# Combining expert outputs: plain gathers and two VectorE additions instead of adding gathers

## What was changed

All eight indirect loads of a block are plain loads into `got`, which holds both experts' rows and has three buffers. VectorE makes two additions a block, the first expert's rows in one tile and the second's in the next. With tiles numbered from 0 and n the largest number of tiles that the block can need, the first addition stands behind VectorE's work of tile n + 5 and the second behind that of tile n + 6 (before, the only one behind tile n + 4). The waits for stored tiles are counted for each of the three store semaphores by itself, so a block waits for no tile past the last that it needs (at least one on each semaphore), where before the number was rounded up to whole groups of three.

```diff
-ADD_LAG = 3
+ADD_LAG = 5
+N_GOT = 3
...
-         "group_no": N_GROUPS, "dump_row": N_TILES}
+         "ring_no": N_TILES, "dump_row": N_TILES}
...
-        got = [sb(f"got{i}", [P, SUB, D]) for i in range(2)]
+        got = [sb(f"got{i}", [P, TOP_K, SUB, D]) for i in range(N_GOT)]
...
             def gather(b):
-                stored = pool.value_load(need_u[0:1, b:b + 1], min_val=16, max_val=N_GROUPS * 16)
                 for k in range(NBUF):
+                    stored = pool.value_load(need_u[0:1, b, k:k + 1], min_val=16, max_val=N_GROUPS * 16)
                     pool.wait_ge(s[f"stored{k}"], stored)
                     pool.nop(nofuse=True)
-                after(pool, "combined", b - 1, alone=True)
-                for j in range(SUB):
-                    nc.gpsimd.indirect_dma_start(
-                        got[b % 2][:, j, :], None, rows_out,
-                        bass.IndirectOffsetOnAxis(ap=slots[:, b, 1, j:j + 1], axis=0)).then_inc(s[f"got1_{b % 2}"], 16)
-                for j in range(SUB):
-                    nc.gpsimd.indirect_dma_start(
-                        xres[:, b * SUB + j, :], None, rows_out,
-                        bass.IndirectOffsetOnAxis(ap=slots[:, b, 0, j:j + 1], axis=0),
-                        compute_op=ALU.add).then_inc(s[f"got0_{b % 2}"], 16)
+                after(pool, "combined", b - N_GOT + 1, alone=True)
+                for k in range(TOP_K):
+                    for j in range(SUB):
+                        nc.gpsimd.indirect_dma_start(
+                            got[b % N_GOT][:, k, j, :], None, rows_out,
+                            bass.IndirectOffsetOnAxis(ap=slots[:, b, k, j:j + 1], axis=0)).then_inc(s[f"got{k}_{b % N_GOT}"], 16)
...
-            link(nc.vector.tensor_tensor(need_g[:], group_no[0:1, :].unsqueeze(1).to_broadcast([1, NB, N_GROUPS]),
-                                         until.unsqueeze(2).to_broadcast([1, NB, N_GROUPS]), ALU.is_lt))
+            link(nc.vector.tensor_tensor(need_g[:], ring_no[0:1].unsqueeze(1).to_broadcast([1, NB, NBUF, N_GROUPS]),
+                                         until.unsqueeze(2).unsqueeze(3).to_broadcast([1, NB, NBUF, N_GROUPS]), ALU.is_lt))
             link(nc.vector.tensor_reduce(need_s[:], need_g[:], AX_X, ALU.add))
-            nc.vector.tensor_scalar(need_u[:], need_s[:], 16.0, None, ALU.mult).then_inc(s["need_ready"], 1)
+            nc.vector.tensor_scalar(need_u[:], need_s[:], 16.0, 16.0, ALU.mult, ALU.max).then_inc(s["need_ready"], 1)
...
-            def add(b):
-
-                after(dve, f"got1_{b % 2}", fills(b, 2) * (SUB * 16), alone=True)
-                after(dve, f"got0_{b % 2}", fills(b, 2) * (SUB * 16), alone=True)
-                nc.vector.tensor_tensor(batch(xres, b), batch(xres, b), got[b % 2][:], ALU.add
-                                        ).then_inc(s["combined"], 1)
+            def add(b, k):
+
+                after(dve, f"got{k}_{b % N_GOT}", fills(b, N_GOT) * (SUB * 16), alone=True)
+                after(dve, "added", b + 1 if k else 0)
+                nc.vector.tensor_tensor(batch(xres, b), batch(xres, b), got[b % N_GOT][:, k], ALU.add
+                                        ).then_inc(s["combined" if k else "added"], 1)
...
+                if first_add(t) is not None:
+                    add(first_add(t), 0)
                 if second_add(t) is not None:
-                    add(second_add(t))
+                    add(second_add(t), 1)
...
-        "group_no": rows(np.arange(N_GROUPS) * NBUF),
+        "ring_no": rows(np.arange(N_TILES).reshape(N_GROUPS, NBUF).T.reshape(-1)),
```

More of the change, by code:

```diff
@@ L106, in build @@
         tile_no = part(table_sb, TABLE, "tile_no")
-        group_no = part(table_sb, TABLE, "group_no")
+        ring_no = part(table_sb, TABLE, "ring_no").rearrange("p (k g) -> p k g", k=NBUF)
         dump_row = part(table_sb, TABLE, "dump_row")
@@ L160, in build @@
         texp = sb("texp", [1, N_TILES], U32)
-        need_g = sb("need_g", [1, NB, N_GROUPS])
-        need_s = sb("need_s", [1, NB])
-        need_u = sb("need_u", [1, NB], U32)
+        need_g = sb("need_g", [1, NB, NBUF, N_GROUPS])
+        need_s = sb("need_s", [1, NB, NBUF])
+        need_u = sb("need_u", [1, NB, NBUF], U32)
         attention = ExitStack()
@@ L246, in build @@
             h_psum h_silu h_high h_low y_psum yT_saved yo_tr yo_ready stored0 stored1 stored2
-            clear_in got0_0 got0_1 got1_0 got1_1 combined out_in""".split()
+            clear_in got0_0 got0_1 got0_2 got1_0 got1_1 got1_2 added combined out_in""".split()
         s = {n: sem(n) for n in names}
```

## What the kernel has to compute

```python
x = x + attention(layernorm(x))                  # 16 x 512 x 128, float32
xn = layernorm(x)
probs = softmax(xn @ gate_w.T)                   # 8 experts
top_v, top_i = top_k(probs, 2)
for e in range(8):
    h = silu(xn @ w1[e] + b1[e])                 # 128 -> 512
    y = h @ w2[e] + b2[e]                        # 512 -> 128
    out = out + y * comb_w[..., e:e + 1]         # the token's weight for e, or 0
return x + out
```

## The kernel as it stood

| | |
|---|---|
| time, median of 3 runs | 630.72 us (628.04 to 633.94) |
| the profiled execution's own time | 626.53 us |
| span of the profile | 624.7 us |
| TensorE busy | 529.6 us (85%) |
| VectorE busy | 463.8 us (74%) |
| GpSimd busy | 373.4 us (60%) |
| ScalarE busy | 297.3 us (48%) |

### One profiled run, no edit

How to read it: one execution, slowest core, us unless ns; L and a number is a source line. 1 busy time by engine, 2 the same in 40 slices (tenths; PEclk the granted TensorE clock), 3 DMA queues, 4 the chain that set the end, 5 groups by cost and what they waited for, 6 DMA issues and landing times.

```text
span 624.7 us, 10647 instructions
## 1 busy us (share of the span) xinstructions
PE 529.6 (85%) x2977; PEld 427.5 (68%) x2977; DVE 463.8 (74%) x1391; ACT 297.3 (48%) x658; POOL 373.4 (60%) x318
## 2 busy tenths in 40 slices
PE   2999899999999999985208999999997999999910
PEld 2778687777777787764206888888885878878800
DVE  6567989888888878876525788888986788878810
ACT  2434333333333323221203777777775677767710
POOL 3333377777667766777750000188848888887885
PEclk9999999999999989995556999999999899999965
DMA  8425777757766610011176676789998899999643
GB/s 295 132 67 177 293 277 286 289 205 289 275 256 257 259 43 28 32 42 45 50 257 218 214 264 236 260 286 293 310 287 262 252 291 313 302 311 291 193 92 63
DMA packets 66826, 134.21 MB, mean 215 GB/s; under 512 B 8144, under 2 KB 26704, under 8 KB 61648
## 3 DMA queue, kind: packets, MB, share of 16 engines
q1 hardware_dynamic: 51408, 116.22, 51.5%
q0 software_dynamic: 15360, 17.32, 12.4%
HBM read 29.82 MB, written 62.54 MB: 148 GB/s over the span
## 4 chain that ended last, share of the span: by engine, by line
PE 65%; DVE 9%; issue 8%; POOL 7%; DMA 6%; ACT 2%; SPq 1%; POOLq 1%; DVEq 0%; ACTq 0%
PE conv L418 5%; PE qp L482 4%; PE rows L413 4%; PE qp L418 4%; PE conv L420 4%; PE conv L419 4%; PE qp L481 4%; PE qp L420 4%; PE qp L419 4%; POOL xres L758 4%; PE kvp L418 3%; PE kvp L420 3%; PE kvp L419 3%; PE kv L442 3%; PE gate_wo L470 3%
## 5 line engine op out<-in xcount | busy, mean ns | idle before, releaser
L717 POOL DMA_INDIRECT rows_in<-yrow,slots x128 | 124.3, 971 | 53.5 <-issue 32.6
L754 POOL DMA_INDIRECT got<-rows_out,slots x64 | 66.3, 1036 | 105.8 <-DMA rows_out<-yo 86.7
L758 POOL DMA_INDIRECT xres<-rows_out,slots x64 | 104.8, 1638 | 19.5 <-issue 18.9
L1064 DVE TENSOR_TENSOR hl<-hf,hh 128x512 fp32r<-128x512 f32 x156 | 108.5, 695 | 5.4
L687 ACT ACTIVATE hf<-qp,wst 128x512 f32<-128x512 f32 x104 | 72.2, 695 | 46.8 <-PE qp L420 38.2
L1062 DVE CAST hh<-hf 128x512 fp32r<-128x512 f32 x156 | 70.6, 453 | 28.1 <-ACT hf L687 26.6
L612 ACT ACTIVATE yrow<-xres,nb,rs 128x128 f32<-128x128 f32 x64 | 26.4, 482 | 55.6 <-DVE nb L932 55.6
L418 PE MATMUL qp<-xT_h,wst 128*128 128x512 f32 x104 | 45.7, 440 | 2.2 <-DVE xT_l L1032 1.6
L739 POOL TENSOR_TENSOR rs<-ve,half 128x8 f32<-128x8 f32 x20 | 35.9, 1795 | 18.9 <-DVE ve L809 17.6
L687 ACT ACTIVATE hf<-kvp,wst 128x512 f32<-128x512 f32 x52 | 36.1, 694 | 21.9 <-PE kvp L420 20.4
L673 ACT ACTIVATE yo<-gate_wo,wv 128x128 f32<-128x128 f32 x156 | 44.3, 373 | 0.8 <-PE gate_wo L413 0.7
(11 more groups left out here) (182 smaller groups left out, 1487.6 us busy)
## 6 DMA issues: line engine op xcount, KB each, us to landing
wst<-wres SPq DMA_DIRECT2D x39, 1030.5 KB, 5.3
rows_out<-tail SPq DMA_DIRECT2D x28, 1280.0 KB
xg<-rows_in SPq DMA_DIRECT2D x39, 272.0 KB, 3.1
rows_out<-yo SPq DMA_DIRECT2D x39, 256.0 KB, 3.4
wraw<-in_w_experts SPq DMA_DIRECT2D x8, 512.0 KB, 4.2
out_x<-xres SPq DMA_DIRECT2D x16, 256.0 KB, 3.5
rows_in<-tail SPq DMA_DIRECT2D x9, 272.0 KB, 2.1
rows_in<-yrow,slots POOLq DMA_INDIRECT x128, 3.9
```

The source lines that it names most:

```text
L717: nc.gpsimd.indirect_dma_start(rows_in, bass.IndirectOffsetOnAxis(ap=slots[:, f, k, j:j + 1], axis=0), rows_of(f)[:, j, :], None).then_inc ...
L754: nc.gpsimd.indirect_dma_start(got[b % 2][:, j, :], None, rows_out, bass.IndirectOffsetOnAxis(ap=slots[:, b, 1, j:j + 1], axis=0)).then_in ...
L758: nc.gpsimd.indirect_dma_start(xres[:, b * SUB + j, :], None, rows_out, bass.IndirectOffsetOnAxis(ap=slots[:, b, 0, j:j + 1], axis=0), com ...
L1064: nc.vector.tensor_tensor(hl[c][:], hf[c][:], hh[c][:].bitcast(F32), ALU.subtract).then_inc(s["h_low"], 1)
```

## Forecast, written ahead of the run

The prediction took TensorE's expert tiles to bound the kernel where the change acts, with GpSimd still gathering after them. It summed 5.9 + 9.0 - 0.5 = 14.4 us of gain to forecast 616 us, range 608 to 626 us.

## Measured

Change in run time: -2.3%.

| | before | after |
|---|---|---|
| time, median of 10 runs | 628.99 us (626.21 to 634.76) | 615.79 us (611.99 to 618.46) |
| ratio to before, 95% interval | | 0.9768 [0.9727, 0.9808] |
| the profiled execution's own time | 626.53 us | 616.8 us |
| span of the profile | 624.7 us | 615.0 us |
| VectorE busy | 463.8 us | 472.7 us |

The account below looks back on a forecast made before the run.

Parts of the forecast that it names:

- GpSimd's rate: Block gathers on GpSimd: 13.1 us a block against 12.9 us for two tiles, so it never catches up after a store's hold.
- The end: Last blocks: three buffers let block 14 start at 588.8 us; sixteen plain gathers follow, the last starting 9.0 us sooner.
- the hole: Expert tiles, 464 to 504 us: 169 matmuls instead of 198; exact waits and two more tiles of lag gain 5.9 us.
- both terms: The gains of 5.9 us in the expert tiles from 464 to 504 us and 9.0 us at the last gather.
- The rival: Expert tiles: additions in every tile delay VectorE's casts, TensorE waits 17 us, about 633 us; chance of slower 0.05.
- the small charge: VectorE: 16 more additions and longer table operations before the first tile, mostly in idle time, cost 0.5 us.

## Afterwards

### Why the prediction was right, and the step that was not

**The main cause.** The prediction took 616 us, and 615.79 us were measured. The gain comes from the plain loads: they let GpSimd catch up with the tiles. Eight gathers of a block took GpSimd 13.1 us while half of them added in the transfer (1.64 us each against 1.04 us), and two expert tiles, the pace at which blocks become ready, take 12.9 us (198 matmuls in 40 us, 32 to a tile). So GpSimd, once a store had held it until 462.46 us of the span, issued twelve blocks without a break and ended at 619.39 us, 21 us after the store of the last tile was issued. With plain loads a block takes 10.5 us (574.94 to 585.44 us for block 13), GpSimd catches up, and its last blocks start as soon as a buffer is free. With the plain loads and their second addition, but the waits, the number of buffers and the place at which a buffer comes free as before, the kernel took 614.29 us, 0.9712 [0.9648, 0.9776] of the time before; with everything but the plain loads it took 622.26 us, 0.9869 [0.9804, 0.9934].

**GpSimd's rate.** That GpSimd needs 13.1 us for a block's gathers against 12.9 us for two tiles, and so never catches up after a hold, was the forecast's first step, and the runs bear it out. The Trainium skill's "Perfetto Trace Analysis", section 'What "DMA-bound" means', describes such a state: the issuing engine's track is full of DMA slices, and the time is that of writing descriptors rather than of moving data. The trace agrees as to the track: before the change GpSimd was busy 32.4 to 32.7 of every 40 us from 464 to 584 us, with 0.30 us between gathers; what that time goes into it doesn't show.

**The end.** The forecast let blocks 14 and 15 follow the addition of block 11, sixteen gathers in a row, and the last start at 608.9 us instead of 617.85 us; in the trace after it started at 608.82 us. That the two agree so closely is chance: the forecast took it from a time in the trace before that came after a hole in the tiles, which the change closes, and the tiles of the profiled execution began 4.8 us later; the two nearly cancel. Counted from the first transposes of the tiles, the last gather came 288.7 us later before and 274.9 us later after, 13.8 us less, where the forecast's whole sum was 14.4 us. Block 14's first gather, counted so, came at 587.80 - 333.93 = 253.87 us, where the forecast's 588.8 us makes 588.8 - 329.17 = 259.63 us; the 5.8 us between them are close to the 5.9 us that it had charged for the hole, and the sixteen gathers took 21.0 us instead of 20.1 us. So both terms have about the right size in the kernel after; what the forecast had wrong is what brings them about.

**The step that failed: which part does it.** The forecast gave 5.9 us to closing a hole in the tiles, where VectorE waited 4.05 us for block 4's gathers, called it one of two things on the path, to be closed by the exact waits and the longer lag, and put the earlier end down to the third buffer. In the kernel before the hole was not on the path: it opened at 477 us, after GpSimd's unbroken chain had begun. With the third buffer and the longer lag alone the hole closed (201 matmuls in the stretch that had 169) and the time was 628.96 us, 0.9977 [0.9947, 1.0007]. The hole counts only once the tiles set the end, and the plain loads bring that about; alone they closed the hole as well (199 matmuls). Nor was the third buffer needed: with two buffers and the addition two tiles earlier a block's gathers wait for an addition behind the same tile (block 14's for one behind tile 37), and the plain loads alone reached the full gain so. The third buffer repays the longer lag: the whole change with two buffers took 624.11 us.

**The exact waits.** Put into the kernel before by themselves they gave 620.87 us, 0.9858 [0.98, 0.9916], by starting block 4's gathers at 454.35 us instead of 462.46 us. Beside plain loads, with two buffers and the shorter lag, they were not needed: in the run with the plain loads alone block 4 was held 12.13 us and the time was that of the whole change.

**The rival and the small charge.** That an addition in every tile would make TensorE wait some 17 us did not come about. From 424 to 584 us it ran 775 matmuls, and 777 in the run that had the third buffer and the longer lag but one addition a block; the tiles of the two began within 0.04 us of each other. Busy time, first after, then in that run:

```profile
424.00:584.00 160.00, 157.50 (x775) 127.61 (x775) 141.53 (x290) 117.84 (x243) 95.49 (x93) 1.00 0.86 297
424.00:584.00 160.00, 157.90 (x777) 128.02 (x777) 136.26 (x279) 117.97 (x244) 125.60 (x92) 1.00 0.95 296
```

Of the 0.5 us charged for the added VectorE work, the part for the longer table operations is not there either: from the last scatter to the first tile's transposes it was 7.22 us before and 7.13 us after.

**What sets the end now.** The release of buffers by VectorE's additions, which stand behind fixed tiles. With a fourth buffer (and its two semaphores) the kernel took 603.16 us, 0.9552 [0.9495, 0.9609] of the time before; with two it took 624.11 us.

### What to carry to other kernels

Compare the time that a helper engine needs for one round with the time in which rounds become ready: at 13.1 us against 12.9 us a hold of 6.6 us stayed to the end, at 10.5 us a hold of 12.1 us was gone five blocks later. A hole in the main engine's work is worth its length only where that engine's stream leads to the end; ask which chain is already unbroken behind it. Lag and number of buffers act together, as the place of the release: where a consumer is moved back by two tiles to be safe, count which buffer the last rounds wait for.

### What the runs showed of the hardware

An adding indirect load cost more than the same bytes moved plainly, and in packets as well. The profile page's DMA queues (packets, MB, share of 16 engines), the software queue before:

```profile
q0 software_dynamic: 15360, 17.32, 12.4%
```

and after:

```profile
q0 software_dynamic: 8192, 17.32, 10.1%
```

All 256 indirect transfers after (128 scatters and 128 gathers) are plain: 32 packets each on average. The 64 adding loads before made 7,168 packets more for the same 17.32 MB, 112 more each, 144 in all if each plain one had its 32 there too, and took GpSimd 0.6 us longer each. Whether the packets are what GpSimd's longer time goes into wasn't measured by itself.
